# The constant part of the attention's values moved from the value products to the residual addition

## The edit

The constant part is made once, with features on the partitions, and the bias `bv` comes as a column. VectorE multiplies it by 1 - alpha. GpSimd adds it to x, a group at a time, into a new tile, which the residual addition reads in the place of x. The values hold `x @ Wv[128:]` alone; the splitting, the three DMAs, the selector rows and the closing products are gone, and the load of WX is issued right after the other loads, with no wait ahead of it. The load of the small operands has 134 columns where it had 261.

```diff
-        small = sb("small", [P, 2 * B + 5 + D])
+        small = sb("small", [P, 2 * B + 6])
...
-            sp.wait_ge(v1_split, 1)
-            for part in range(3):
-                sp.dma_start(v1_rows[part * GB:(part + 1) * GB, :, :], v1_parts[:, part, :]).then_inc(v1_moved, 16)
             sp.dma_start(WX[:, :, :], wx_in).then_inc(ld_wx, 16)
...
+            pool.wait_ge(v1_ready, 1)
+            for c in range(NC):
+                cols, batch = slice(c * CT, (c + 1) * CT), slice(c * CB, (c + 1) * CB)
+                pool.wait_ge(ld_x[c], 16)
+                nc.gpsimd.tensor_tensor(x_and_v1[:, cols].rearrange("p (b t) -> p b t", t=S),
+                                        xT[:, cols].rearrange("p (b t) -> p b t", t=S),
+                                        v1T[:, batch].unsqueeze(2).to_broadcast([D, CB, S]),
+                                        ALU.add).then_inc(with_v1, 1)
...
                     dve.wait_ge(o_ps, c + 1)
+                    dve.wait_ge(with_v1, c + 1)
                 nc.vector.tensor_tensor(x_run[:, steps, c * CB:(c + 1) * CB].rearrange("p t b -> p b t"),
                                         bank[B_O[c]][:, :].rearrange("p (b t) -> p b t", t=S)[:, :, steps],
-                                        xT[:, c * CT:(c + 1) * CT].rearrange("p (b t) -> p b t", t=S)[:, :, steps],
+                                        x_and_v1[:, c * CT:(c + 1) * CT].rearrange("p (b t) -> p b t", t=S)[:, :, steps],
                                         ALU.add).then_inc(done, 1)
...
+            dve.wait_ge(ld_small, 16)
+            nc.vector.tensor_scalar(rest_of_alpha[:, :], ALPHA, -1.0, 1.0, ALU.mult, ALU.add).then_inc(rest_ready, 1)
             dve.wait_ge(side_mm, 1)
-            v1_ps = bank[B_V1][0:B, 0:D]
-            nc.vector.tensor_copy(v1_parts[:, 0, :], v1_ps).then_inc(v1_chain, 1)
...
-            nc.vector.tensor_copy(v1_parts[:, 2, :], v1_r2[:, :]).then_inc(v1_split, 1)
...
+            dve.wait_ge(rest_ready, 1)
+            nc.vector.tensor_scalar(v1T[:, :], bank[B_SIDE][:, SIDE_V:SIDE_V + B], BV, rest_of_alpha[:, :], ALU.add,
+                                    ALU.mult).then_inc(v1_ready, 1)
             dve.wait_ge(qk1_ready, 2)
...
                 for g in range(CG):
-                    mm(bank[B_V[c % 2]][:, g * D:(g + 1) * D], xT[:, c * CT + g * P:c * CT + (g + 1) * P], wv[:, 1, :],
-                       start=g == 0, stop=False, skip_group_check=True)
-                if c == 0:
-                    pe.wait_ge(rows_ready, 3)
-                    pe.wait_ge(v1_moved, 16 * 3)
-                mm(bank[B_V[c % 2]][:, :], group_rows[:, :],
-                   v1_rows[:, c * CG:(c + 1) * CG, :].rearrange("r g d -> r (g d)"),
-                   start=False, stop=True, skip_group_check=True).then_inc(v_ps, 1)
+                    last = mm(bank[B_V[c % 2]][:, g * D:(g + 1) * D], xT[:, c * CT + g * P:c * CT + (g + 1) * P],
+                              wv[:, 1, :], start=True, stop=True)
+                last.then_inc(v_ps, 1)
...
                 pe.wait_ge(ld_wv, 16)
-                mm(bank[B_V1][0:B, 0:D], condT_jg, wv[:, 0, :], start=True, stop=False)
-                mm(bank[B_V1][0:B, 0:D], ones[0:1, 0:B], bv_row, start=False, stop=True).then_inc(side_mm, 1)
+                mm(bank[B_SIDE][:, SIDE_V:SIDE_V + B], wv[:, 0, :], condT, start=True, stop=True)
                 mm(bank[B_SIDE][:, SIDE_Q:SIDE_Q + B], wv[:, 2, :], condT_jg, start=True, stop=True)
...
                 pe.wait_ge(ident_ready, 2)
-                pe.wait_ge(v1_split, 1)
-                mm(bank[B_V1][0:1, ABS_ROW:ABS_ROW + P], abs_sum[:, :], ident[:, :], start=True,
+                mm(bank[B_ABS][0:1, ABS_ROW:ABS_ROW + P], abs_sum[:, :], ident[:, :], start=True,
```

More of the change, by code:

```diff
@@ L61, in attention_then_stacked_recurrences @@
         v_tok = sb("v_tok", [P, NG, D])
-        small = sb("small", [P, 2 * B + 5 + D])
+        small = sb("small", [P, 2 * B + 6])
         condT = small[:, 0:B]
         condT_jg = small[:, B:2 * B]
-        BQ1, BK1, BQ2, BK2, ALPHA = (small[:, 2 * B + i:2 * B + i + 1] for i in range(5))
-        bv_row = small[0:1, 2 * B + 5:2 * B + 5 + D]
+        BQ1, BK1, BQ2, BK2, ALPHA, BV = (small[:, 2 * B + i:2 * B + i + 1] for i in range(6))
         wqk = sb("wqk", [D, 2, D])
@@ L73, in attention_then_stacked_recurrences @@
         condTs = sb("condTs", [D, B])
-        group_rows = sb("group_rows", [3 * GB, P], bf16)
         gate_cols = sb("gate_cols", [96, NGATE, PB], bf16)
@@ L78, in attention_then_stacked_recurrences @@
         e1, l1, p1 = sb("e1", [P, NG]), sb("l1", [P, NG]), sb("p1", [P, NG])
-        v1_r1, v1_r2 = sb("v1_r1", [B, D]), sb("v1_r2", [B, D])
-        v1_parts = sb("v1_parts", [B, 3, D], bf16)
-        v1_rows = sb("v1_rows", [3 * GB, NG, D], bf16)
+        rest_of_alpha, v1T = sb("rest_of_alpha", [P, 1]), sb("v1T", [D, B])
+        x_and_v1 = sb("x_and_v1", [D, B * S])
         sc_d, sc_e, prob = sb("sc_d", [P, NG, S]), sb("sc_e", [P, NG, S]), sb("prob", [P, NG, S])
@@ L121, in attention_then_stacked_recurrences @@
         SPARE_BANK, END_BANK = 7, 0
[L122 to L125, removed]
+        B_ABS, B_SIDE, B_QK, B_V, B_S, B_O = 0, 1, (2, 3, 4), (0, 1), (6, 7), (4, 2, 5, 3)
+        SIDE_V, SIDE_Q, SIDE_K, SIDE_S = 0, B, 2 * B, 3 * B
+        ABS_ROW, ABS_MAX = 0, P
+        bound_ps = bank[B_ABS][:, ABS_MAX:ABS_MAX + 1]
         ld_x = [sem(f"ld_x{c}") for c in range(NC)]
@@ L130, in attention_then_stacked_recurrences @@
         ld_wh, ld_wx, ld_gb = sem("ld_wh"), sem("ld_wx"), sem("ld_gate_bias")
-        v1_moved, stored, warm_zero = sem("v1_moved"), sem("stored"), sem("warm_zeroed")
+        stored, warm_zero = sem("stored"), sem("warm_zeroed")
         table_loaded = sem("table_loaded")
-        rows_zero, cols_zero = sem("group_rows_zeroed"), sem("gate_cols_zeroed")
-        rows_ready, cols_ready = sem("group_rows_ready"), sem("gate_cols_ready")
+        cols_zero, cols_ready = sem("gate_cols_zeroed"), sem("gate_cols_ready")
         ones_ready, probT_zero = sem("ones_ready"), sem("probT_zero")
@@ L138, in attention_then_stacked_recurrences @@
         l1_ready, r1_ready, p1_ready = sem("l1_ready"), sem("r1_ready"), sem("p1_ready")
-        v1_chain, v1_split = sem("v1_chain"), sem("v1_split")
+        rest_ready, v1_ready, with_v1 = sem("rest_of_alpha_ready"), sem("v1T_ready"), sem("x_and_v1_ready")
         q_ps, k_ps, q_ready, k_ready = sem("q_in_psum"), sem("k_in_psum"), sem("q_ready"), sem("k_ready")
@@ L190, in _ @@
             nc.gpsimd.memset(ones[:, :], 1.0).then_inc(ones_ready, 1)
-            nc.gpsimd.memset(group_rows[:, :], 0.0).then_inc(rows_zero, 1)
             nc.gpsimd.memset(ident[:, :], 0.0).then_inc(ident_ready, 1)
@@ L196, in _ @@
             nc.gpsimd.memset(probT[:, :, :], 0.0).then_inc(probT_zero, 1)
[L197 to L201, removed]
             nc.gpsimd.memset(gate_cols[:, :, :], 0.0).then_inc(cols_zero, 1)
@@ L465, in largest_abs_sum @@
                 dve.wait_ge(abs_row, 1)
-                nc.vector.tensor_reduce(abs_max[0:1, 0:1], bank[B_V1][0:1, ABS_ROW:ABS_ROW + P], axis=AX.X,
+                nc.vector.tensor_reduce(abs_max[0:1, 0:1], bank[B_ABS][0:1, ABS_ROW:ABS_ROW + P], axis=AX.X,
                                         op=ALU.max).then_inc(abs_max_ready, 1)
@@ L501, in scale_step @@
                                             ALU.logical_shift_left).then_inc(scale_ready, 1)
+            dve.wait_ge(ld_small, 16)
+            nc.vector.tensor_scalar(rest_of_alpha[:, :], ALPHA, -1.0, 1.0, ALU.mult, ALU.add).then_inc(rest_ready, 1)
             dve.wait_ge(side_mm, 1)
-            v1_ps = bank[B_V1][0:B, 0:D]
-            nc.vector.tensor_copy(v1_parts[:, 0, :], v1_ps).then_inc(v1_chain, 1)
[L507 to L513, removed]
-            nc.vector.tensor_copy(v1_parts[:, 2, :], v1_r2[:, :]).then_inc(v1_split, 1)
-            dve.wait_ge(side_mm, 2)
-            dve.wait_ge(ld_small, 16)
             nc.vector.tensor_scalar(q1T[:, :], bank[B_SIDE][:, SIDE_Q:SIDE_Q + B], BQ1, None,
@@ L944 @@
     cond_jg = cond.reshape(B // GB, GB, D).transpose(1, 0, 2).reshape(B, D)
-    bv = np.zeros((D, D), a["bv"].dtype)
-    bv[0] = a["bv"]
     gate_bias = np.zeros((96, 3, D), a["L1_b"].dtype)
@@ L953 @@
         "xT_in": a["x"].transpose(2, 0, 1),
-        "small_in": np.concatenate([cond.T, cond_jg.T] + [column(a[n]) for n in ("bq1", "bk1", "bq2", "bk2", "alpha")] + [bv], axis=1),
+        "small_in": np.concatenate([cond.T, cond_jg.T] + [column(a[n]) for n in ("bq1", "bk1", "bq2", "bk2", "alpha", "bv")], axis=1),
         "wqk_in": blocks(a["Wq2"], a["Wk2"]),
```

## What the kernel has to compute

```python
X1e = broadcast(cond[:, None, :], (64, 32, 128))
V  = concatenate([X1e, x], -1) @ Wv + bv        # = x @ Wv[128:] + (cond @ Wv[:128] + bv)
A2 = (x @ Wq2 + bq2) @ (x @ Wk2 + bk2).T * s    # per batch row, 32x32
A1 = (X1e @ Wq1 + bq1) @ (X1e @ Wk1 + bk1).T * s
A  = softmax(A2) - alpha * softmax(A1)
x  = x + A @ V
x  = x + lstm1(x, h0=cond); x = x + rnn(x, h0=cond); x = x + lstm3(x, h0=cond)
```

## Baseline

| | before |
|---|---|
| median of 3 runs | 117.39 us |
| profiled execution, its own time | 117.51 us |
| span of the profile | 115.7 us |
| PE / PEld busy | 104.4 / 86.0 us (90% / 74%) |
| DVE busy | 87.9 us (76%) |
| ACT busy | 69.6 us (60%) |
| POOL busy | 24.8 us (21%) |
| granted TensorE clock, mean | 0.996 |

### Profiler output for the unedited kernel

How to read it: one execution, slowest core, us unless ns; L and a number is a source line. 1 busy time by engine, 2 the same in 40 slices (tenths; PEclk the granted TensorE clock), 3 DMA queues, 4 the chain that set the end, 5 groups by cost and what they waited for, 6 DMA issues and landing times.

```text
span 115.7 us, 3970 instructions
## 1 busy us (share of the span) xinstructions
PE 104.4 (90%) x1470; PEld 86.0 (74%) x1470; DVE 87.9 (76%) x452; ACT 69.6 (60%) x347; POOL 24.8 (21%) x53
## 2 busy tenths in 40 slices
PE   6799999998798999999999999999999999996840
PEld 2144557887696989889898898988989889784610
DVE  0006599996688889898898988989889898895541
ACT  5048657891444767658676586766866668674430
POOL 7842800000010130311303213032030320303110
PEclk9999999999999999999999999999999999999998
DMA  2993510000000000001001001010000000000000
GB/s 59 264 372 111 162 59 3 0 6 0 0 0 6 3 4 25 23 0 31 16 7 28 3 23 28 1 31 0 23 27 1 23 9 26 23 6 23 0 23 23
DMA packets 3934, 4.24 MB, mean 37 GB/s; under 512 B 620, under 2 KB 3020, under 8 KB 3916
## 3 DMA queue, kind: packets, MB, share of 16 engines
q1 hardware_dynamic: 3772, 3.87, 10.6%
q10 hardware_dynamic: 144, 0.13, 0.5%
HBM read 2.90 MB, written 1.05 MB: 34 GB/s over the span
## 4 chain that ended last, share of the span: by engine, by line
DVE 55%; PE 24%; ACT 8%; issue 5%; DMA 4%
DVE ig_fc L580 13%; DVE bank L586 11%; PE bank L672 7%; DVE hlo L619 6%; PE bank L770 5%; DVE h L600 5%; DVE hhi L592 5%; DMA wqk<-wqk_in 4%; ACT gates L322 4%; PE bank L755 4%; DVE x_run L612 3%; DVE h2lo L606 3%; DVE x_run L442 3%; DVE probT L437 3%; PE bank L764 2%
## 5 line engine op out<-in xcount | busy, mean ns | idle before, releaser
L755 PE MATMUL bank<-x_run,WXs 128*128 128x128 f32 x256 | 38.2, 285 | 1.1 <-DVE x_run L612 0.6
L755 PEld LDWEIGHTS bank<-x_run,WXs 128*128 128x128 f32 x256 | 32.3, 192 | 2.1 <-DVE x_run L612 1.0
L322 ACT ACTIVATE gates<-bank 128x128 f32<-128x128 f32 x64 | 17.7, 277 | 15.2 <-PE bank L770 11.9
L580 DVE TENSOR_TENSOR ig_fc<-gates,bank 128x128 f32<-128x128 f32 x64 | 18.3, 286 | 8.6 <-ACT bank L331 8.1
L764 PE MATMUL bank<-hhi,WHhi 128*128 128x64 f16 x248 | 23.0, 193 | 1.2 <-DVE hhi L592 1.1
L764 PE MATMUL bank<-hhi,WHlo 128*128 128x64 f16 x248 | 22.7, 193 | 0.0
L347 ACT ACTIVATE bank<-bank 128x64 f32<-128x64 f32 x64 | 13.3, 208 | 11.7 <-DVE bank L586 9.6
L764 PEld LDWEIGHTS bank<-hhi,WHhi 128*128 128x128 f16 x248 | 17.7, 97 | 2.9 <-DVE hhi L592 2.2
L229 POOL TENSOR_TENSOR x_run<-x_run,h 128x128 f32<-128x128 f32 x15 | 7.4, 492 | 56.4 <-DVE h L600 56.4
L770 PE MATMUL bank<-hlo,WHhi 128*128 128x64 f16 x248 | 17.8, 195 | 1.6
L764 PEld LDWEIGHTS bank<-hhi,WHlo 128*128 128x128 f16 x248 | 16.9, 98 | 0.4
(11 more groups left out here) (106 smaller groups left out, 160.5 us busy)
## 6 DMA issues: line engine op xcount, KB each, us to landing
xT<-xT_in SPq DMA_DIRECT2D x4, 256.0 KB, 5.8
out<-x_run SPq DMA_DIRECT2D x16, 64.0 KB, 1.6
WH<-wh_in SPq DMA_DIRECT2D x1, 576.0 KB, 6.2
WX<-wx_in SPq DMA_DIRECT2D x1, 576.0 KB, 4.6
wv<-wv_in SPq DMA_DIRECT2D x1, 256.0 KB, 5.0
gb_in<-gate_bias_in SPq DMA_DIRECT2D x1, 144.0 KB, 6.3
small<-small_in SPq DMA_DIRECT2D x1, 130.5 KB, 4.7
wqk<-wqk_in ACTq DMA_DIRECT2D x1, 128.0 KB, 5.0
```

Of the source, the lines that this page charges most:

```text
L322: nc.scalar.activation(L.gates[:, 0:2, :], pair_cols(L.banks[(t // 2) % 2], 0, 2, t % 2), ACT.Sigmoid, scale=unscale).then_inc(L.if_r, 1)
L580: nc.vector.tensor_tensor(L.igfc[:, :, :], L.gates[:, 0:2, :], L.g_and_c, ALU.mult).then_inc(L.igfc_r, 1)
L755: last = mm(bank[L.banks[p % 2]][:, g * PB:(g + 1) * PB], WXs[:, L.w0 + g, :], x_of(p), start=False, stop=False, skip_group_check=True)
```

## A guess before measuring

The prediction had VectorE set the end of the attention from 13.97 us on. Leads of 0.36 us (bias row) and 0.07 us (closing product) sum to 0.43 us, kept through untouched recurrences: 116.95 us, range 116.5 to 117.5 us.

## Timing with the edit

The edit cost 3.5% of the run time.

The changed kernel took 121.47 us, median of 6 runs (120.96 to 122.36), against 117.37 us for the kernel before (117.0 to 117.71, 6 runs beside it): a ratio of 1.035, with a 95% interval of 1.032 to 1.039. It is slower by 4.1 us. The forecast was 116.95 us, and its range of 116.5 to 117.5 us did not hold the time.

What follows compares the result with a forecast made beforehand.

Steps and rivals of the forecast that it cites:

- GpSimd's four new additions: GpSimd, from about 14.3 us: 1.2 to 2.0 us each, ended by 22.3 us, ahead of the first residual addition at 23.15 us.
- "a tenth" of 8 us: VectorE's bound stretch, 14 to 22 us: sharing SBUF access with GpSimd might stretch it so, losing 0.8 us against 0.43 us.
- the slower case: Strongest way to slower: GpSimd's additions stretch VectorE's 14 to 22 us, time 117.8 us; chance of over 0.3% slower 0.13.
- The lead: TensorE ahead of group 1's scores: removing the bias row's two passes brings the whole VectorE run forward by 0.36 us.
- The four closing products: TensorE, value groups: the one ahead of the last scores takes 0.32 us, but only 0.07 us of its removal counts.
- VectorE as the later one: At the other three removed closing products on TensorE, VectorE was taken to finish later, so their removal was counted at nothing.

## Afterwards

### Why the prediction was wrong

The prediction said that GpSimd's four new additions would be free, since they end before the first residual addition needs them. That step failed. They do end in time (18.89 us, first use at 26.55 us), and each takes 1.00 us from start to start, less than the 1.2 to 2.0 us of the estimate. The cost lay not in their end but in what VectorE does beside them, and that was put at nothing in the sum and taken as a side risk of "a tenth" of 8 us.

**The main cause.** While GpSimd's additions ran without a gap, one small step of VectorE, the product of the reciprocal, alpha and the exponential (128x16 elements), took 4.26 us and not 0.23 us. VectorE sets the end in that stretch, so the next step came 4.02 us later behind it; with what the change gained ahead of the stall and lost elsewhere, the first product on the residuals started at 31.21 us and not at 27.96 us, 3.25 us later. The changed kernel with the same additions put beside VectorE's transpositions took 117.29 us and not 121.47 us; the kernel before with nothing but four such additions put in took 120.42 us, 2.9 us more than its 117.57 us. So the additions are the loss and their place makes it; a cost of the rest of the change doesn't show (ratio 0.9998, interval 0.9955 to 1.0040, with the additions moved away).

**The shape of the cost.** The forecast of the slower case, 117.8 us, had VectorE's work stretched in proportion. There is no such stretch: steps that read PSUM, reductions, transpositions and reciprocals kept their length to a few hundredths beside GpSimd's additions, and steps with two tensor inputs in SBUF, begun during one of GpSimd's instructions, stood still until GpSimd let go. With all four additions held until the scaled condition was made, just the two steps of that kind that they met grew, from 0.28 to 0.51 and 0.93 us, and the kernel took 117.99 us. With the small step made by two plain products, the first took 4.26 us. The Trainium skill, page "SBUF — State Buffer", section "Who interferes with whom", has this as an exclusive lock on a port pair that the two engines share: a VectorE instruction with two SBUF inputs contends with a GpSimd instruction that reads SBUF, and of the lock, told there for VectorE's two-port modes, it says that "the other **fully blocks** (not throttle)". These rows agree in which steps wait. By the Trainium skill's words there the lock is held for the whole instruction, 1.0 us here; the steps that got in behind the instruction that they had met (0.51, 0.93 and 0.90 us) agree, but in four kernels the step waited through all four additions, 3.7 to 4.3 us, and there the measurement decides.

**The lead.** It was put at 0.36 us, the passes of the bias row, ahead of the scores of group 1. It was 0.96 us at that point. The constant's own product, with 64 moving columns and not 128, took 0.17 us and not 0.36 us, and the product behind it 0.22 us and not 0.36 us: the side products took 0.61 us and not 1.31 us, which gives 0.70 us. The other 0.26 us stand at the start: the first projection began at 5.57 us and not at 5.83 us, in this execution. The term was mis-sized, the mechanism right.

**The waits for TensorE in VectorE's run.** The four closing products were counted at one place alone, at 0.07 us: VectorE's idle time before the last row maximum. The traces show 0.31 us from the steps behind the stalled one to the first product on the residuals. With the additions moved away the same stretch took 12.37 us and not 12.67 us. 0.16 us of it lie ahead of the last row maximum: it started 0.19 us after the step before it and not 0.35 us, since a step that waits for nothing starts before the 0.28 us of the one ahead are over. 0.18 us lie at the three residual additions before that product, which start at 25.80 us and let it start at 27.38 us (1.58 us), where before it was 26.20 and 27.96 us (1.76 us). There the prediction had VectorE as the later one, and it was TensorE: before, the last attention product ended at 27.40 us and the last residual addition started at 27.44 us.

**The gate bias.** The load of the recurrences' input weights was left out of the sum. Issued early, it landed 7.6 us after issue and not 4.6 us, the gate bias's own load 7.1 us and not 6.3 us, and GpSimd began on the bias at 11.27 us and not at 10.64 us. That the early load delayed the other is argued and not shown: no run moves it back, and in executions with the same loads GpSimd began at 10.83 to 11.68 us. VectorE was earlier by then, so its step `l`, which makes the softmax's sum, met GpSimd's subtraction: 0.67 us and not 0.16 us. This took half of the lead, also in the kernel with the additions moved away (0.68 us).

**The clock.** TensorE, starved for 2.91 us, was granted half its clock, 1.2 GHz, from 21.7 to 25.1 us. With seven products of zeros put into that idle time the clock stayed full there, but the first product on the residuals started at 31.32 us, no earlier than 31.21 us, and the kernel took 121.27 us (ratio 1.031, interval 1.025 to 1.036). So the halved clock there is a consequence, and the 0.2 us by which the median was lower are within the interval. The remaining 0.8 us between the 3.2 us lost at the start and the 4.0 us by which ScalarE's last step is late come in the last steps, where the profiled execution had half the clock from 110.5 to 113.9 us, and the kernel before had all of it to its last product. That is true of this pair of executions and doesn't explain the medians: two of the six executions of the changed kernel, with a mean granted clock of 0.999 and 1.000, took 121.82 and 121.44 us. What makes the clock fall there in some executions and not in others was not tried. With the additions moved away a lead of 0.66 us was lost at a halved clock in the last steps too, and whether the change without its collision is worth anything stays open: 0.9998, with an interval of 0.9955 to 1.0040.

**Left open.** Why the wait lasts for one addition in some cases and for all in others: the steps that waited for all had 128x16 elements and had begun in the first addition or in GpSimd's conversion right ahead of it; those let in after one addition of an unbroken run had 128x128 and had begun in the second and the third. No run here varies the size or the point alone. Open too is what makes up the 4.1 us beyond the 3.25 us at the first product on the residuals: 0.3 us of it lie outside the span of the profile (device time less span was 2.12 to 2.19 us, and 1.84 to 1.90 us with the additions moved away), and the rest differs from execution to execution.

### What to carry to other kernels

Before work is moved to GpSimd, list what VectorE does at the same time, not only when GpSimd must be done. If VectorE's steps there have two inputs in SBUF, or are tensor_scalar steps on SBUF, and VectorE sets the end, each may stand still for up to as long as GpSimd runs without a gap: put GpSimd's work beside transpositions, reductions or steps that read PSUM, which took the loss from 4.1 us to nothing that could be told from zero here, or at least leave gaps in it. And an estimate for a moved piece should take in what else comes earlier with it: half of the lead was lost to a meeting that no line of the change touched.

### What the runs showed of the hardware that was not expected

- A VectorE step of 128x16 waited 3.7 to 4.3 us for four GpSimd additions of 128x512 in an unbroken run, in four kernels, as scalar_tensor_tensor, tensor_tensor and tensor_scalar; with gaps of 0.14 us between the additions it waited 0.67 us. In three of the four kernels the step had begun 0.16 to 0.18 us before the first addition, in GpSimd's conversion of the gate bias, which the addition follows without a gap; in the fourth it began in the first addition. The Trainium skill, page "Perfetto Trace Analysis", section "GPSIMD Engine Instruction", says to treat a GpSimd instruction's span in a hardware profile as unreliable and to go by the spacing of starts; the additions overlap by 0.03 us in the trace (1.04 us each, 1.00 us from start to start), which agrees.
- In all these traces a blocked step ended 0.03 or 0.04 us after the GpSimd instruction that it last waited for where it had 128x16 elements, and 0.15 us after it where it had 128x128, so what it lost was set by how early in that instruction it had begun. GpSimd's fp32-to-bf16 conversions block as well: the first of the gate bias stretched a 128x16 step with two inputs in SBUF from 0.15 us to 0.49 us in one kernel and to 0.28 us in another.
- Steps of tensor_scalar with a single tensor input in SBUF were blocked too: `l`, 128x16, by up to 4.1 us, and the scaled condition, 128x64, by 0.54 us. Those of 128x1 beside GpSimd's work kept their 0.10 to 0.15 us. The Trainium skill, page "SBUF — State Buffer", section "Who interferes with whom", counts tensor_scalar among the operations that can take the shared pair; the trace agrees for these two.
- GpSimd paid little: its additions that met VectorE's steps took 1.09 us twice and 1.20 us once, and not 1.04 to 1.05 us. The one of 1.20 us, in the kernel with the gaps, started together with a VectorE step of 128x128 with two inputs in SBUF, which kept its 0.29 us.
